# A graph network on one core: order of two VectorE steps in the weighted spreadings, and transfers of three chunks instead of one

## What was changed

In a weighted spreading VectorE does `weigh` of unit u-2 ahead of `third_term` of unit u-5, where the order was the other. In all spreadings but the first, one transfer brings the places of three chunks into one half of a ring of six chunks; for the unweighted ones, which had a ring of three, the second half lies in `slots`. Such a transfer waits until all three chunks of its half have been compared, and a chunk waits for the transfer of all three. The stage that reads the records by `src` (`recc`) also loads three chunks at a time. The spreading with `extra` keeps a transfer for each chunk and a ring of three.

```diff
-        slots = sb("slots", [P, 2 * NS])
+        slots = sb("slots", [P, max(2 * NS, W * D + RS * CH * B * P // 2)])
...
-                        for c in range(many):
+                        for c in range(0, many, RS):
+                            n = min(RS, many - c)
                             if not first:
 
-                                lone_wait(sp, s_meta, i * RC + (c + 1 - RC))
-                                lone_wait(sp, s_found, i * RC + (c + 1 - RC))
-                            sp.dma_start(recc[:, c, :, :].rearrange("p (g k) f -> p g (k f)", k=B),
-                                         slot_rows[:, bass.ds(i * RG + c * CH, CH), :]).then_inc(ld[c], 16)
+                                lone_wait(sp, s_meta, i * RC + (c + RS - RC))
+                                lone_wait(sp, s_found, i * RC + (c + RS - RC))
+                            sp.dma_start(recc[:, c:c + n, :, :].rearrange("p c (g k) f -> p (c g) (k f)", k=B),
+                                         slot_rows[:, bass.ds(i * RG + c * CH, n * CH), :]).then_inc(ld[c // RS], 16)
...
-            RP = RS if extra or not weighted else RC
+            RP = RS if extra else RC
...
-                places = scoped(s, f"exp_places{e}", [P, RP, CH * B * P], BF16)
+                places = scoped(s, f"exp_places{e}", [P, RS, CH * B * P], BF16)
+                if weighted and not extra:
+                    later_places = scoped(s, f"exp_later_places{e}", [P, RS, CH * B * P], BF16)[:, :, :]
+                elif not weighted:
+                    later_places = slots[:, W * D:W * D + RS * CS * P // 2].bitcast(BF16).rearrange(
+                        "p (q n) -> p q n", q=RS)
...
-                            for c in range(many):
+                            for c in range(0, many, 1 if extra else RS):
+                                n = 1 if extra else min(RS, many - c)
                                 if c >= RP or not first:
-                                    lone_wait(sp, x_oh, i * RC + (bc + c + 1 - RP))
-                                sp.dma_start(places[:, c % RP, :],
-                                             srel_row[:, bass.ds((i * RG + c * CH) * (P * B), CH * P * B)
-                                                      ].to_broadcast([P, CH * P * B])).then_inc(x_ld[c % RP], 16)
+                                    lone_wait(sp, x_oh, i * RC + (bc + c + (1 if extra else RS) - RP))
+                                to = places[:, c % RS:c % RS + n, :] if c % RP < RS else later_places[:, 0:n, :]
+                                sp.dma_start(to.rearrange("p c n -> p (c n)"),
+                                             srel_row[:, bass.ds((i * RG + c * CH) * (P * B), n * CH * P * B)
+                                                      ].to_broadcast([P, n * CH * P * B])
+                                             ).then_inc(x_ld[c % RS] if extra else x_three[c // RS], 16)
...
-                            dve.wait_ge(x_ld[c % RP], (i * per_turn + (ba[c % RP] + c // RP + 1)) * 16)
+                            if extra:
+                                dve.wait_ge(x_ld[c % RS], (i * AGAIN + (c // RS + 1)) * 16)
+                            else:
+                                dve.wait_ge(x_three[c // RS], (i + (ba[c // RS] + 1)) * 16)
...
-                        steps = ((UC + 3, third_term), (UC, weigh))
+                        steps = ((UC, weigh), (UC + 3, third_term))
```

More of the change, by code:

```diff
@@ L884, in gnn_kernel @@
             number1 = scoped(s2, "number1", [P, NG], F32)
-            ld, sts = sems("s2_load", RC), sems("s2_sent", RC)
+            ld, sts = sems("s2_load", 2), sems("s2_sent", RC)
             s_delta, s_num = sem("s2_delta"), sem("s2_number")
@@ L909, in fields @@
                         f = recc[:, c, :, :].rearrange("p (g k) f -> p g k f", k=B)
-                        act.wait_ge(ld[c], i * 16 + 16)
+                        act.wait_ge(ld[c // RS], i * 16 + 16)
                         if not first:
@@ L931, in shifts @@
                         ws = windows(DVE_ENGINE, win_d, i * RG + c * CH, CH)
-                        dve.wait_ge(ld[c], i * 16 + 16)
+                        dve.wait_ge(ld[c // RS], i * 16 + 16)
                         for g in range(CH):
@@ L1180, in _ @@
                                 slice(w0, w1)).then_inc(pj_out, 1)
-        x_ld, x_st = sems("exp_load", RC), sems("exp_store", RC)
+        x_ld, x_st = sems("exp_load", RS), sems("exp_store", RC)
         x_oh, x_mm, x_out = sem("exp_onehot"), sem("exp_rows"), sems("exp_out", 2)
@@ L1189, in gnn_kernel @@
         n_exp, n_unit, n_out, n_weighted = [0], [0], [0], [0]
-        n_ring = [0] * RC
+        x_three = sems("exp_load_three", 2)
+        n_three = [0, 0]
         def split(c, dve, to, of, rest):
@@ L1212, in expand @@
             (n_weighted if weighted else n_out)[0] += UC * CHUNKS // (1 if weighted else 2)
-            RP = RS if extra or not weighted else RC
[L1215 to L1218, removed]
+            RP = RS if extra else RC
+            ba = list(n_three)
+            if not extra:
+                for h in range(2):
+                    n_three[h] += TURNS + (REST > h * RS)
             bc = e * CHUNKS
@@ L1221, in expand, with places_at @@
             with ExitStack() as s:
-                places = scoped(s, f"exp_places{e}", [P, RP, CH * B * P], BF16)
+                places = scoped(s, f"exp_places{e}", [P, RS, CH * B * P], BF16)
[4 more added lines that the diff above has]
+                        "p (q n) -> p q n", q=RS)
+                    assert W * D + RS * CS * P // 2 <= slots.shape[1]
+                def places_at(c):
+                    return later_places[:, c - RS, :] if c % RP >= RS else places[:, c % RS, :]
                 onehot = h1_flat[:, 0:RS * CS * P // 2].bitcast(BF16).rearrange("p (q n e) -> p q n e", q=RS, e=P)
@@ L1342, in compare @@
                             dve.tensor_scalar(onehot[:, c % RS, :, :].rearrange("p n e -> p (n e)"),
-                                              places[:, c % RP, :], pcol1[:, :], None,
+                                              places_at(c), pcol1[:, :], None,
                                               ALU.is_equal).then_inc(x_oh, 1)
```

## The computation

```python
# L0: once, weighted
xw = jnp.matmul(x, w)
msgs = adj_vals[:, None] * xw[edge_src]
agg = jax.ops.segment_sum(msgs, edge_dst, num_segments=N_NODES)
...
# L1: once, with a gate made of edge features and of embeddings of both ends
msg = gate * h[dst] * (cw * mj)[:, None]
agg = jax.ops.segment_sum(msg, src, num_segments=N)
...
# L2: twice, weighted
def spmm(edge_index, edge_weight, x, n):
    src, dst = (edge_index[0], edge_index[1])
    msgs = x[src] * edge_weight[:, None]
    return jax.ops.segment_sum(msgs, dst, num_segments=n)
...
# L3: three times, unweighted (the weights are put on the nodes)
def prop(h):
    return jax.ops.segment_sum(w[:, None] * h[row], col, num_segments=n)
```

## Baseline

| what | before |
|---|---|
| median of 3 runs | 17090.02 us (17089.46 to 17147.68) |
| the profiled execution | 17148.14 us, span 17146.3 us |
| granted TensorE clock, mean | 0.77 |
| busy share PE / DVE / ACT / POOL | 65% / 71% / 44% / 45% |
| DMA | 4103.19 MB, mean 239 GB/s |
| `exp_places` transfers | x1662, 512.0 KB each |
| `recc` transfers | x277, 448.0 KB each, 4.5 us to landing |

### Its profile

How to read it: one execution, slowest core, us unless ns; L and a number is a source line. 1 busy time by engine, 2 the same in 40 slices (tenths; PEclk the granted TensorE clock), 3 DMA queues, 4 the chain that set the end, 5 groups by cost and what they waited for, 6 DMA issues and landing times. The chain is left out here.

```text
span 17146.3 us, 581067 instructions
## 1 busy us (share of the span) xinstructions
PE 11139.3 (65%) x193059; PEld 9232.3 (54%) x194033; DVE 12115.6 (71%) x25807; ACT 7472.6 (44%) x21291; POOL 7754.0 (45%) x7665
## 2 busy tenths in 40 slices
PE   5677666676402666767767577777775676666667
PEld 4555555555301455745546455655565565565567
DVE  9666666666532666789987766776678777777775
ACT  0211211221121455844447444754474475466465
POOL 0677777777775344023330255025504713722720
PEclk8777777777655898988889665976597698798788
DMA  8334333333474776979989677878698988988986
GB/s 321 119 122 125 123 122 123 124 122 123 144 186 89 264 282 214 321 268 337 334 244 310 212 265 240 274 264 265 211 307 300 379 277 318 382 281 307 385 286 201
DMA packets 1719990, 4103.19 MB, mean 239 GB/s; under 512 B 337506, under 2 KB 626240, under 8 KB 1719094
## 3 DMA queue, kind: packets, MB, share of 16 engines
q1 hardware_dynamic: 1288470, 3065.78, 54.8%
q0 software_dynamic: 431248, 1034.11, 16.0%
q10 hardware_dynamic: 144, 1.60, 0.0%
HBM read 2932.16 MB, written 1702.21 MB: 270 GB/s over the span
## 5 line engine op out<-in xcount | busy, mean ns | idle before, releaser
L1443 POOL DMA_INDIRECT messages<-exp_stage,exp_block_rows x3324 | 3451.0, 1038 | 5398.6 <-DVE exp_stage L1361 2825.9
L845 POOL DMA_INDIRECT records<-rec,row_i x3125 | 3114.9, 997 | 1444.6 <-issue 809.4
L1584 PE MATMUL sum_sums<-sum_slots,sum_onehot 128*128 128x48 bf16 (+1 forms) x93072 | 2678.4, 183 | 883.2 <-DVE h L1510 670.7
L1584 PEld LDWEIGHTS sum_sums<-sum_slots,sum_onehot 128*128 128x128 bf16 x93072 | 2522.2, 96 | 1135.9 <-issue 1133.9
L1301 PE MATMUL exp_rows<-tab,h 128*128 x39888 | 2059.7, 211 | 558.4 <-ACT exp_stage L1399 387.3
L1301 PEld LDWEIGHTS exp_rows<-tab,h 128*128 128x128 bf16 x39888 | 1813.9, 111 | 987.1 <-issue 861.2
L1541 ACT ACTIVATE sum_onehot<-iota_b,sum_late_places 128x128 bf16<-128x128 bf16 x5817 | 1910.1, 391 | 765.4 <-PE sum_sums L1584 682.1
L1307 PE MATMUL exp_rows<-tab,h 128*128 x13296 | 1435.0, 282 | 927.6 <-ACT exp_stage L1423 600.1
L1307 PEld LDWEIGHTS exp_rows<-tab,h 128*128 128x128 bf16 x13296 | 1211.2, 125 | 1151.1 <-issue 1115.5
L1361 DVE TENSOR_TENSOR exp_stage<-exp_times,exp_stage 128x384 bf16<-128x384 f32 x1662 | 926.8, 558 | 1094.3 <-ACT exp_stage L1407 1094.2
L668 ACT COPY rec<-emeta 128x40 f32 (+1 forms) x625 | 140.2, 224 | 3078.1 <-DMA records<-rec,row_i 3077.9
(11 more groups left out here) (299 smaller groups left out, 22063.4 us busy)
## 6 DMA issues: line engine op xcount, KB each, us to landing
sum_slots<-messages SPq DMA_DIRECT2D x1662, 576.0 KB, 5.3
exp_places<-src_places SPq DMA_DIRECT2D x1662, 512.0 KB
sum_slots<-messages SPq DMA_DIRECT2D x277, 600.0 KB, 5.4
messages<-zeros SPq DMA_DIRECT2D x124, 1149.0 KB
l_places<-dst_places SPq DMA_DIRECT2D x277, 512.0 KB, 6.3
recc<-records SPq DMA_DIRECT2D x277, 448.0 KB, 4.5
l_gate<-records SPq DMA_DIRECT2D x277, 448.0 KB
records<-fill SPq DMA_DIRECT2D x215, 576.0 KB, 12.9
```

The costliest lines, as they stand in the source:

```text
L845: pool.indirect_dma_start(rec_dram, bass.IndirectOffsetOnAxis(ap=row_i[:, g, k:k + 1], axis=0), rec[:, g, k, :], None).then_inc(put[g], 16)
L1443: pool.indirect_dma_start(lines, bass.IndirectOffsetOnAxis(ap=row_d[:, c, g:g + 1], axis=0), stage[:, c, g, :], None, element_offset=0 if ...
L1584: last = pe.matmul(sums[:, c % RS, g, 0:width], onehot[:, c % RS, g * B + k, :], of[:, n * width:(n + 1) * width], start=n == 0, stop=n == ...
```

## Timing with the edit

The edit saved 4.4% of the run time.

The changed kernel takes 16333.2 us (median of 8 runs, 16320.11 to 16387.89) against 17092.08 us (8 runs), a ratio of 0.9557 with a 95% interval of 0.9539 to 0.9574. The profiled execution has a span of 16387.7 us, 758.6 us less than before. Executions of one kernel differ by up to some 70 us; the traces show where such a difference can lie, for the stretch behind the last collecting took 155.7 us in the profiled executions before and after and 99.2 us in that of the new order alone, at a granted TensorE clock of 0.52 and 0.83.

The account below looks back on a forecast made before the run. The prediction took a VectorE-ScalarE ring as the weighted spreadings' bound; 432 us from plain units and 266 us with embeddings, about 700 us, were cut to 670, giving 16420 us, between 16250 and 16640, with 0.95 for faster.

Parts of the forecast that it names:

- the ring of waits between VectorE and ScalarE: Weighted spreadings: four alternating VectorE and ScalarE steps, 2.08 us less a small overlap, set the pace; no engine is full.
- the ring's break: Weighted spreadings: weighing first takes the next weighing out of the wait, saving about 700 us, taken as 670.
- Plain weighted units, from 1.96 to 1.57 us, 432 us in all: Two weighted spreadings without embeddings: 0.39 us less per unit, 432 us together.
- the DMA share, scaled to full: Weighted spreadings: shares of 0.81 and 0.79 would reach 1 at about 1.58 and 1.76 us a unit, a soft cap.
- The floor of VectorE, 1.35 us by busy time: Plain weighted units: VectorE's busy time, 208.15 / 154 = 1.35 us, as a next bound; 1.45 us with embeddings.
- the scatter's slower draining: Weighted spreadings: may lose some of the 700 us gain, so 670 us was taken.
- TensorE, 1.45 us a unit, read as a second floor: Plain weighted units: TensorE's busy time, 223.38 / 154 = 1.45 us at clock 0.61, as a next bound; 1.53 with embeddings.
- Units with embeddings, from 2.24 to 1.76 us, 266 us: Spreading with embeddings, where ScalarE's extra copy of 0.37 us joins: 0.48 us less over 554 units, 266 us.
- The transfers, plus or minus 40 us: Three-chunk transfers move the same bytes: plus or minus 40 us on the unweighted spreadings, nothing on the records.
- The reason given: Unweighted spreadings: the DMA engines are full already, so a deeper ring gains little.
- The strongest way to the other side: Unweighted stages: 1.5 MB bursts hold up the scatter, 0.9 us more per chunk, 750 us, total 17170 us; slower: 0.02.

## Looking back

### Why the prediction was right, and where its terms were off

**The main cause** is the ring of waits between VectorE and ScalarE in the weighted spreadings. There a unit is one group of rows: VectorE weighs it (`weigh`), ScalarE casts a first and a second bf16 part of it, and VectorE makes the third part (`third_term`). Before, VectorE waited 0.60 us a unit for the second cast of ScalarE ahead of the third part, and began the next weighing only behind it, while ScalarE's next cast needed that weighing. The steps of a unit, 0.56 + 0.48 + 0.48 + 0.56 us, thus ran one after the other: 2.08 us less the overlap of neighbouring steps, and 1.96 us measured. Shown in three ways: the new order alone took the kernel from 17084 to 16281 us (ratio 0.9524), all other things left as they were; the new transfers with the old order had the same wait, 214.9 us in 358 units, and took 17151 us; and the old order, with the third part taken of a unit one further back, did not have this wait either and took 16406 us (its plain units took 1.60 us, as each `weigh` then stood right behind the third part whose PSUM buffer it takes). The last run shows that the dependence was the cost, and not that weighing must be first for the sake of the other engines.

**The forecast of 16420 us (16250 to 16640)** held, with 16333 us measured, and its mechanism was the one that the runs show. That it came within 90 us is in part two errors of opposite sign: the ring's break gave 812 us (in the trace) where 698 were summed up and 670 kept, and the transfers took back 51 us or more where nothing was counted, give or take 40. Its terms were these.

- *Plain weighted units, from 1.96 to 1.57 us, 432 us in all.* They came to 820.5 / 554 = 1.48 us, which is 525 us. The term was too small by 93 us, as it took the DMA share, scaled to full, as the limit (1.58 us). That scaling misjudges: share had been 0.81 at 265 GB/s before, but was 0.96 at 347 GB/s after, so bytes per unit of share rose. The floor of VectorE, 1.35 us by busy time, was nearer, yet too low too: by start times a chunk of two units takes 2.84 us, 1.42 a unit, since one `weigh` in two stands right behind the third part whose PSUM buffer it takes. With most of the bytes of places left out the unit took 1.42 us, so these bytes cost the other 0.06 us. Through which wait they do is open. The prediction named the scatter's slower draining, and in the changed kernel ScalarE did wait 72.3 us in 471 units until the scatter had emptied a stage buffer, and no longer when the bytes were out. But with the new order and single transfers it waited only 0.3 us in 458 units for one, at a DMA share of 0.95, and a unit took 1.46 us all the same.
- *TensorE, 1.45 us a unit, read as a second floor.* It was none. At the faster pace TensorE was busy 235.72 / 201 = 1.17 us a unit, and the granted clock was 0.89 instead of 0.61. So a busy time measured at a mean of 0.61, between the levels of 1.2 and 2.4 GHz, was no floor for a schedule with a higher clock. The Trainium skill, page "TensorE: Matmul & The Clock Gate", section "Part 1: The HAM clock gate (the "warmup" mystery)", says that a recently idle TensorE is throttled to 1.2 GHz and a busy one runs at 2.4; in this stage the direction agrees, 0.61 to 0.89 as TensorE's busy time rose from 223.38 to 235.72 of 300 us. The end of the kernel does not agree: there TensorE was busy without a gap for 90 us at a granted clock of 0.50 (lines in the last section).
- *Units with embeddings, from 2.24 to 1.76 us, 266 us.* They came to 949 / 554 = 1.71 us and 287 us. Here the DMA engines do hold: with an eighth of the places' bytes the stage took 862 us, 1.56 a unit.
- *The transfers, plus or minus 40 us.* They cost 51 us in the trace (12 us in each unweighted spreading, and 16 us in the stretches ahead of the five spreadings that use them), and 0.43% (0.27 to 0.59), or 73 us, when timed alone in the old order. Against the kernel with the new order alone the changed kernel's median is 52 us longer, and its trace 68 us longer from the spreading with embeddings to the last collecting. All of these lie above the 40 us allowed. The reason given, that the DMA engines are full and a deeper ring can't help, was right for the depth: with single transfers and six chunks of places those spreadings took 739 to 742 us, like with a ring of three (734 to 742 us). The loss lies in the merging. A chunk now waits for three, and a burst of 1.5 MB stands against the scatter; which of the two counts wasn't separated. That the stretches ahead of the spreadings grew because the first chunk's places come only with the third's is argued, not shown.

**The strongest way to the other side**, bursts that cost each unweighted chunk 0.9 us, had the right sign and a far too large price: 35 us over 831 chunks is 0.04 us a chunk.

**Larger transfers.** The Trainium skill, page "Perfetto Trace Analysis", section "DMA Optimizations", says that batching small transfers, for instance from 2 KB to 4 or 8 KB, can improve throughput much. In the unweighted spreadings the packets of places were of 96.45 MB / 26492 = 3.6 KB and became 95.26 MB / 8712 = 10.9 KB, and the engine time per MB stayed the same (0.545 and 0.551% of the window). Here, on DMA engines busy for 99% of the time, the measurement shows no gain between 3.6 and 10.9 KB.

### What to carry to other kernels

Where an engine's idle time stands before one instruction and its releaser waits in turn for the same engine's next instruction, add up the steps of that ring: if they make the period, move the independent step ahead of the wait or take the dependent one a unit later. Check how far back each buffer's reuse reaches, or the new distance ends in a wait on the step just issued. And a transfer on full DMA engines was not made cheaper here by merging, with packets of 3.6 KB before it; time the parts of a change by themselves, since here the small loss of one hid behind the large gain of the other.

### What the runs showed of the hardware

- In the traces of the changed kernel and of the one with the third part a unit later, a VectorE instruction with PSUM operands of 128x384 starts 0.47 us after the start of the one ahead (0.55 us long) if it waits for nothing, and 0.76 to 0.77 us after it if it waits for that instruction: 0.3 us more, of which the trace shows 0.22 as idle. The sum of busy times misses it.
- The granted clock doesn't follow TensorE's busy time alone: before the change it was 0.61 in a stage where TensorE was busy 223.38 of 300 us, and 0.90 in one where it was busy 206.41 of 300.
- The DMA share isn't proportional to the bytes moved: 0.81 at 265 GB/s and 0.96 at 347 GB/s in the same stage of the two kernels.
- The granted clock can stay at its lower level while TensorE has no gap at all, and can rise in the same code. The last stretch holds the same 685 matmuls in every kernel; after the same pause of TensorE, some 15 us, it ran at 0.50 (1.2 GHz) throughout in the profiled executions before and after, and rose within some 10 us to 1.00 (2.4 GHz) in those of the five kernels that change one part by itself. This is 155.7 against 99.2 us. Why one execution gets one and another the other is not shown. The changed kernel, then the one with the new order alone, by window, length, busy time and number of instructions of PE, PEld, DVE, ACT and POOL, granted clock, DMA share and GB/s:

```profile
16250.00:16340.00 90.00, 90.00 (x435) 88.65 (x434) 6.02 (x17) 20.24 (x38) 0.00 (x0) 0.50 0.00 1
...
16180.00:16240.00 60.00, 60.00 (x540) 59.88 (x539) 7.79 (x22) 24.51 (x46) 0.00 (x0) 0.97 0.01 1
```
